# Pads' scatter moved ahead of the last group's rows, and the first layer norm's centring and scaling moved from VectorE to ScalarE

## What was changed

The pads' scatter is issued ahead of the last group's eight scatters. For the first layer norm, VectorE computes only 128x8 values: minus the mean, the reciprocal, and their product. ScalarE squares `h2` with minus the mean as bias, and a new stage `normal1`, between `o_back` and `keys`, writes the eight tiles of `hn` with reciprocal and product as scale and bias. The readers of `hn` wait on the new semaphore.

```diff
--- before.py
+++ after.py
@@ -199,7 +199,7 @@
         raw = [tile.rearrange("p (y x) -> p y x", x=IMG) for tile in (work[:].rearrange("p n w -> p (n w)"), b2s[:])]
         norms = sb("norms", [P, 6, W])
         xc, sq, hn, xc2, sq2, hn2 = (norms[:, n, :].rearrange("p (t c) -> p t c", c=C) for n in range(6))
-        ssum = sb("ssum", [P, 3, TILES])
+        ssum = sb("ssum", [P, 5, TILES])
         ssum2 = sb("ssum2", [P, 3, TILES])
         am = sb("am", [P, 2, W])
         state = sb("state", [P, 2 * STEPS, C])
@@ -306,6 +306,7 @@
         s_htok = sem("s_htok")
         s_h = sem("s_h")
         s_ln1 = sem("s_ln1")
+        s_hn = sem("s_hn")
         s_sq1 = sem("s_sq1")
         s_turn1 = sem("s_turn1")
         s_hnT = sem("s_hnT")
@@ -598,11 +599,12 @@
                     pool.memset(pad_rows[:, :, RANK1:RANK1 + 1], FAR).then_inc(pads_set, 1)
                 pool.wait_ge(s_rows, ROWS * (g + 1))
                 pool.wait_ge(s_pos, POS * (g + 1))
+                if g == GROUPS - 1:
+                    pad_ends()
                 for t in range(TILES):
                     nc.gpsimd.indirect_dma_start(
                         slots, bass.IndirectOffsetOnAxis(posi[home(g)][:, t:t + 1], 0),
                         rows[home(g)][:, t, :], None).then_inc(s_sent[home(g)], 16)
-            pad_ends()
             pool.wait_ge(filled1, 16)
             last_slot = pool.alloc_register("last_slot")
             pool.reg_mov(last_slot, SLOTS1 - 1)
@@ -695,7 +697,7 @@
                             m.then_inc(s_conv, 1)
 
             def turn_hn(g):
-                pe.wait_ge(s_ln1, LN * (g + 1))
+                pe.wait_ge(s_hn, TILES * (g + 1))
 
                 if isinstance(g, int):
                     if g >= 2:
@@ -1214,8 +1216,15 @@
                         v.wait_ge(s_vtok, g)
                 v.tensor_tensor(out_, xc_[:], wide(sums[:, 2, :]), ALU.mult).then_inc(s_ln, 1)
 
+            def minus_mean(g, sums, s_ln):
+                v.wait_ge(s_ln, LN * g + 1)
+                v.tensor_scalar(sums[:, 3, :], sums[:, 0, :], -1.0 / C, None, ALU.mult).then_inc(s_ln, 1)
+
             def center1(g):
-                center(g, xc, ssum, s_ln1)
+                if later(g):
+                    v.wait_ge(s_sq1, SQ * g)
+                    v.wait_ge(s_hn, TILES * g)
+                minus_mean(g, ssum, s_ln1)
 
             def center2(g):
                 center(g, xc2, ssum2, s_ln2)
@@ -1229,7 +1238,8 @@
             hn_rows = hn[:]
 
             def scaled1(g):
-                scaled(g, xc, hn_rows, ssum, s_ln1, s_turn1)
+                v.wait_ge(s_ln1, LN * g + 3)
+                v.tensor_tensor(ssum[:, 4, :], ssum[:, 3, :], ssum[:, 2, :], ALU.mult).then_inc(s_ln1, 1)
 
             def scaled2(g):
                 if later(g):
@@ -1578,8 +1588,18 @@
                     act.wait_ge(s_score, 2 * g)
                 act.activation(hnT[:], ps_turn[:, :], ACT.Identity, bias=onef[:]).then_inc(s_hnT, 1)
 
+            def normal1(g):
+                act.wait_ge(s_ln1, LN * (g + 1))
+                if later(g):
+                    act.wait_ge(s_turn1, g)
+                    act.wait_ge(s_ktok, g)
+                    act.wait_ge(s_vtok, g)
+                for t in range(TILES):
+                    act.activation(hn[:, t, :], h2[:, home(g)][:, t, :], ACT.Identity, scale=ssum[:, 2, t:t + 1],
+                                   bias=ssum[:, 4, t:t + 1]).then_inc(s_hn, 1)
+
             def keys(g):
-                act.wait_ge(s_ln1, LN * (g + 1))
+                act.wait_ge(s_hn, TILES * (g + 1))
                 if later(g):
                     act.wait_ge(s_pmm, 2 * g)
                 act.activation(ktok.rearrange("p (t c) -> p t c", c=C), hn, ACT.Identity, bias=onef[:]
@@ -1590,6 +1610,12 @@
                 if later(g):
                     act.wait_ge(s_omm, 2 * g)
                 act.copy(qT[:], ps_q[:, :]).then_inc(s_q, 1)
+
+            def squares_around(g, sq_, sums, s_sq):
+                for t in range(TILES):
+                    act.activation(sq_[:, t, :], h2[:, home(g)][:, t, :], ACT.Square,
+                                   bias=sums[:, 3, t:t + 1], accum_out=sums[:, 1, t:t + 1]).then_inc(s_sq, 1)
+                act.wait_ge(s_sq, SQ * g + TILES)
 
             def squares(g, xc_, sq_, sums, s_sq):
 
@@ -1653,12 +1679,12 @@
 
             def square1(g):
                 act.wait_ge(s_ln1, LN * g + 2)
-                squares(g, xc, sq, ssum, s_sq1)
+                squares_around(g, sq, ssum, s_sq1)
                 act.activation(ssum[:, 2, :], ssum[:, 1, :], ACT.Sqrt, scale=1.0 / C,
                                bias=kc[:, K_EPS:K_EPS + 1]).then_inc(s_sq1, 1)
 
             act.wait_ge(bias_ok, 1)
-            pipeline((2, square2), (0, h_bias), (1, q_back), (0, h_back), (2, hn2_back), (0, square1), (1, o_back),
+            pipeline((2, square2), (0, h_bias), (1, q_back), (0, h_back), (2, hn2_back), (0, square1), (1, o_back), (0, normal1),
                      (0, keys), (0, hn_back), (2, logits), (0, v_tokens), (2, hn2_keep), (0, rest_of_images))
```

## The computation

```python
def _layernorm(x, axis=-1, eps=1e-05):
    m = jnp.mean(x, axis=axis, keepdims=True)
    v = jnp.var(x, axis=axis, keepdims=True)
    return (x - m) / jnp.sqrt(v + eps)
...
    h = _L0_tok_ref(x, ...)                       # batch norm, conv 3x3, linear
    h = jnp.concatenate([jnp.broadcast_to(cls_tok, (h.shape[0], 1, h.shape[2])), h], axis=1)
    h = h + _L0_attn_ref(_layernorm(h, axis=-1), L0_attn_Wqkv, L0_attn_bqkv)
    h = h + _L0_ffn_ref(_layernorm(h, axis=-1), L0_ffn_Wr, ...)   # scores * decay mask; top 2 of 64 experts
    return h
```

## Where the time went without the edit

| | |
|---|---|
| median of 3 runs | 771.16 us (770.06 to 773.34) |
| profiled execution | 767.01 us, span 765.2 us |
| TensorE matmul busy | 626.4 us (82%) |
| VectorE (DVE) busy | 563.6 us (74%) |
| ScalarE (ACT) busy | 464.7 us (61%) |
| GpSimd (POOL) busy | 463.6 us (61%) |
| 200 to 220 us: PE, DVE, ACT, POOL busy | 19.23, 19.06, 13.70, 12.72 us; granted clock 1.00 |
| L602, slot scatters of groups | x128, 143.5 us |
| L617 and L626, scatters of the expert phases | x160 each, 156.9 and 156.5 us |

### One profiled run, no edit

The page is one execution under the profiler, slowest core; times in us unless marked ns, Lnnn a source line. Parts: engine busy times, 40 slices in busy tenths (PEclk is TensorE's granted clock), DMA queues, the critical chain, the costliest instruction groups (busy, mean ns, idle before and its releaser), DMA issues.

```text
span 765.2 us, 18341 instructions
## 1 busy us (share of the span) xinstructions
PE 626.4 (82%) x4942; PEld 422.0 (55%) x4942; DVE 563.6 (74%) x2451; ACT 464.7 (61%) x1591; POOL 463.6 (61%) x457
## 2 busy tenths in 40 slices
PE   2599889999999865729999989889999999888900
PEld 1244556656665554427677655555577777656600
DVE  5245899999999998856677778877298998767700
ACT  3568766666667653427899867767266666545300
POOL 0000355566648555666777777777377777777775
PEclk9889999999999987768999999999999999999965
DMA  8312299991000172042443233321422233223200
GB/s 286 95 30 48 54 241 160 176 163 43 23 18 20 45 322 46 26 110 69 98 93 81 73 77 76 80 51 24 117 69 77 73 80 80 68 77 81 68 16 1
DMA packets 85738, 65.67 MB, mean 86 GB/s; under 512 B 35280, under 2 KB 77038, under 8 KB 85341
## 3 DMA queue, kind: packets, MB, share of 16 engines
q1 hardware_dynamic: 70622, 45.78, 28.3%
q0 software_dynamic: 14464, 18.94, 8.6%
q10 hardware_dynamic: 576, 0.07, 0.1%
HBM read 30.33 MB, written 33.24 MB: 83 GB/s over the span
## 4 chain that ended last, share of the span: by engine, by line
PE 34%; POOL 15%; issue 12%; SPq 11%; DVE 10%; ACT 10%; DMA 6%; ACTq 1%; POOLq 0%; DVEq 0%
POOL out L626 13%; PE ps_conv L692 10%; SPq L536 9%; PE ps_turn L826 5%; PE ps_k L857 2%; PE ps_q L857 2%; PE ps_v L781 2%; PE ps_o L764 2%; PE ps_o L771 2%; ACT img L1672 2%; ACT img L1682 2%; PE ps_q L727 2%; DMA img<-img 2%; DVE ssum L1189 1%; DVE am L1244 1%
## 5 line engine op out<-in xcount | busy, mean ns | idle before, releaser
L602 POOL DMA_INDIRECT slot_rows<-rows,posi x128 | 143.5, 1121 | 138.3 <-DVE rows L1166 101.6
L626 POOL DMA_INDIRECT out<-img,ydst x160 | 156.5, 978 | 59.8 <-issue 46.3
L617 POOL DMA_INDIRECT second_rows<-img,ydst x160 | 156.9, 981 | 55.7 <-issue 44.2
L1498 DVE SCALAR_TENSOR_TENSOR img<-b2s,img 64x64 f32<-64x64 f32 (+1 forms) x544 | 148.6, 284 | 38.7 <-ACT img L1672 24.0
L826 PE MATMUL ps_turn<-kc 128*128 128x512 f32 x284 | 155.6, 644 | 0.0
L1712 ACT COPY work<-wall 128x192 f32 x216 | 58.5, 347 | 31.3 <-issue 21.9
L1597 ACT ACTIVATE norms<-norms 128x64 f32<-128x64 f32 x256 | 61.6, 243 | 18.6 <-DVE norms L1201 18.5
L1672 ACT ACTIVATE img<-img 128x64 f32<-128x64 f32 x160 | 56.8, 426 | 0.0
L826 PEld LDWEIGHTS ps_turn<-kc 128*128 128x128 f32 x284 | 46.9, 199 | 12.9 <-issue 11.7
L692 PE MATMUL ps_conv<-img,wtap 128*64 128x512 f32 x192 | 47.3, 645 | 4.2 <-DMA img<-img 4.2
L1682 ACT COPY img<-ps_conv 65x512 f32<-65x512 f32 x40 | 23.1, 578 | 41.3 <-PE ps_conv L839 41.3
(11 more groups left out here) (276 smaller groups left out, 1372.9 us busy)
## 6 DMA issues: line engine op xcount, KB each, us to landing
second_rows<-empty SPq DMA_DIRECT2D x1, 10800.0 KB, 84.3
img<-second_rows SPq DMA_DIRECT2D x40, 270.0 KB
wall<-experts SPq DMA_DIRECT2D x1, 6144.0 KB, 19.1
img<-slot_rows SPq DMA_DIRECT2D x96, 35.5 KB
second_rows<-img,ydst POOLq DMA_INDIRECT x160, 2.3
out<-img,ydst POOLq DMA_INDIRECT x160
img<-slot_rows SPq DMA_DIRECT2D x128, 17.8 KB
work<-x SPq DMA_DIRECT2D x4, 512.0 KB, 6.7
```

The lines of the kernel that those rows point to most:

```text
L602: nc.gpsimd.indirect_dma_start(slots, bass.IndirectOffsetOnAxis(posi[home(g)][:, t:t + 1], 0), rows[home(g)][:, t, :], None).then_inc(s_se ...
L617: nc.gpsimd.indirect_dma_start(slots1, bass.IndirectOffsetOnAxis(ydst[r][:, k:k + 1], 0), xin[r][:, k, :], None, bounds_check=last_slot, o ...
L626: nc.gpsimd.indirect_dma_start(out_rows, bass.IndirectOffsetOnAxis(ydst[r][:, k:k + 1], 0), xin[r][:, k, ACC:ROW1], None, bounds_check=las ...
L1498: m = v.scalar_tensor_tensor(acc, b2s[half, bass.ds(e, C)], weight(block_)[half], acc, ALU.mult, ALU.add)
```

## Timing with the edit

Run time went up by 7.6%.

The kernel takes 830.64 us (median of 4 runs, 824.65 to 832.67) where it took 772.04 us in the same comparison. The ratio is 1.0757, with a 95% interval of 1.0716 to 1.0798: 58.6 us slower. The forecast had the direction and most of the mechanism, but 805 us and a range up to 814.

A forecast was written before the change was run, and what follows sets the result against it. The prediction took the token stages as bound by a chain of waits through TensorE in program order, and everything after as paced by GpSimd. 771.2 + 41 (late tiles, net) - 7 (pads) = 805 us, range 794 to 814.

The forecast's parts named there:

- main chain: Token stages: the 15.53 us trip runs through TensorE in program order: attention products, back-copy, projection, router, convolution.
- The late tiles hold up TensorE: Token-stage trip: projection waits 3.8 us from the back-copy's start, where it waited 0.63; plus 3.2 us a trip.
- The 2 us taken off for the last trips: End of the token stages: 2 us less loss, because DVE is the limit in the last trips.
- The gain of the centring: Token-stage chain ahead of the mask: 0.69 us of centring becomes one small operation, gaining 0.45 us a trip.
- The pads: After the token stages: scatter 8.9 us earlier, removing GpSimd idle times of 6.25 and 1.27 us; 6.9 us saved.
- Paced by GpSimd: Everything after GpSimd's idle times at the fourth unit's loads follows its pace of 1.28 us a scatter.
- The other side: Token stages: TensorE finds slack for late tiles; 0.45 us times 15 and the pads come off, 757 us; faster 0.04.

## Review

### Why the prediction was wrong, and where it was right

The main cause of the loss: TensorE runs its instructions in program order, and the turn of the first norm, with projection, router and next convolution behind it, now has to wait 3.37 us in each of 15 trips of the group pipeline (8.0 in the first of the 16) for eight ScalarE (ACT) tiles that start only after the attention result is copied back. That shifts the chain of each trip by 3 us, and the idle time brings TensorE's granted clock down to half, another 1.6 us in most trips. With nothing changed but TensorE's order (turn behind projection and router), the kernel took 787.82 us instead of 830.64; with the tiles as late, but the time until they come filled with three dummy matmuls, it took 806.85. The forecast was 805 us with a range of 794 to 814: direction and main chain right, the time too low.

- **The late tiles hold up TensorE: right.** The forecast put eight tiles at 2.70 us; they took 2.76 or 2.77. It put the projection 3.8 us after the start of the back-copy; the trace has 3.78. A steady trip at full clock was forecast at 15.53 + 2.7 = 18.2 us and took 18.51. The 2 us taken off for the last trips were not there: with the clock kept up the last two were still 2.9 and 2.5 us longer than before. The Trainium skill, page "ScalarE: Activation LUTs", section "What ACT_TABLE_LOAD costs", says that each per-partition scale or bias operand adds about 93 ns to an activation; the trace agrees: 243 ns for a square with neither, 334 with the bias, 429 for a tile with both.
- **The step that failed: the clock was not in the sum.** The forecast put a new wait of over 3 us into the trip and left every TensorE duration behind it as it had been. By the end of that wait or just behind it the granted clock goes from 1.00 to 0.50, 2.4 to 1.2 GHz, for 3 to 4 us in the trips shown, and turn, projection and router together take up to 1.6 us longer: 20.1 us a trip in six steady trips, 18.5 in the two that kept full clock. Filling the wait gave back 23.8 us. That kernel, at 806.85 us, is where the forecast stood, but in part by luck: its trace has the token stages 44.3 us longer than before where the forecast had 41, and the 7 us taken off for the pads did not show when they were moved alone (2.0 us, not clear of noise). These misses do not cancel; what hides them is the spread of the runs, as the profiled executions differ by 43.3 us and the medians by 34.5. The Trainium skill, page "TensorE: Matmul & The Clock Gate", section "HAM oscillation — how this bites in real kernels", tells of a kernel whose matmuls restart at the lower clock after the wait in every pass of its loop; the trace here agrees for most trips, with 0.50 behind the 3.37 us wait, and has 1.00 in all steady trips once the wait was 0.60 us; two trips kept 1.00 through the long wait.
- **The gain of the centring: mis-sized.** Forecast 0.45 us a trip. The centring now takes 0.17 us instead of 0.69, and the mask did start earlier after the sum, but the next operation, which reads the ranks, then waited 0.24 us for TensorE's rank matmuls; from the start of the copy of h to the key-value products the chain is 2.92 us instead of 2.98, so 0.06 us was gained. The rest of VectorE's relief, 11.5 us of busy time, was beside the chain.
- **The pads: the wait went, the gain did not follow.** The forecast took 6.9 us off, on the ground that GpSimd paces everything after. (It moved the scatter from 328.95 to 320.06 us, but that is the second of the last group's eight; the first starts at 318.74, so 10.2 us earlier, which the sum does not use.) Moved alone, the pads gave 770.39 us against 772.38, between 5.4 us less and 0.6 more. The removed wait is in the trace, and GpSimd ends the first expert phase 6.5 us earlier, but the second phase starts 2.3 us earlier only: its start hangs on TensorE's last unit and 16.6 us of filler behind it. That filler began only 3.9 us earlier: in the first phase TensorE's waits for loads fell from 25.0 us to 5.5, but those for ScalarE rose from 3.1 to 12.0, and the same matmuls kept it busy 197.5 us instead of 190.7, at a mean granted clock of 0.91 instead of 0.93. "Paced by GpSimd" held within a phase and not across the turn.
- **The other side** (tiles that hold nothing up, 757 us) did not occur. Its premise, that TensorE has other work for the time of the tiles, is what the changed order of TensorE (turn behind projection and router) supplies, and even so the kernel was at 787.82, because the convolution still follows the tiles.

What stays open: single stalls of over 4 us without a releaser, as on TensorE in the profile of the pads' move alone (4.4 us) and on ScalarE in that of the full change (4.4 us at the start of the expert phases). They lie in single executions, and may be part of why runs of the kernel before spread from 767 to 778 us; their cause was not tried. Whether the pads' move is worth 2 to 3 us or nothing is not settled either: 2.0 us by itself, 2.7 in the presence of the norm's part, both within their intervals. Nor is it known why two trips kept the full clock.

### What to carry to other kernels

When work moves to an engine with idle time, look at when its result is wanted and at what stands behind the waiting instruction in the consumer's program, not at the engine's busy share: ScalarE had 6 us of each 20 free, and the loss came from the place of eight short instructions in the order. If a change makes TensorE wait a few microseconds in a loop, price the matmuls behind the wait at half clock as well; independent work moved ahead of the wait brings both terms down (830.64 to 787.82 us here), filler in it only the second (806.85). A wait removed at the start of a phase is only a gain if the engine that starts the next phase also comes earlier.

### What the runs showed of the hardware that was not expected

The same wait of 3.37 us cost about 1.6 us in six of eight steady trips and nothing in two: the trips from 138.04 and 237.04 us took 18.51 and 18.52 us, the others 20.1. Where the fall lies within the gap differs too. In the trip shown TensorE was idle from about 196.3 to 199.6 us with 1.00 recorded, and 0.50 began between 200 and 201 us; in an earlier trip the wait ended at 159.36 us, 1.00 stands up to 159, and the stretch from 159 to 160 us has 0.71. There the slow stretch falls wholly on work of the chain. In other trips the clock fell while TensorE was still waiting: 0.54 from 74 to 75 us with the wait ending at 75.56, and 0.73 from 118 to 119 us with the wait ending at 119.72. That 48 extra matmuls, 2.84 us of them in a trip, make a kernel 23.8 us faster was not in the prediction either; it was expected only once the trace of the full change had shown the clock.
